# Two graph-plus-mixture layers on one core: layer 0's expert tiles in float32 with per-tile weights, x3 in one pass, next norms beside the last tiles

### What does this kernel compute?

```python
x = x + _L0_gnn_ref(_layernorm(x), adj, ...)    # h = x W + b; hp = leaky(adj h); c = sigmoid(gate([x, hp])); c x + (1 - c) hp
x = x + _L0_ffn_ref(_layernorm(x), ...)         # top 2 of 8 experts, 128 -> 256 -> 128, gelu between
x = x + _L1_gnn_ref(_layernorm(x), adj, ...)    # prelu(adj (x W + b))
x = x + _L1_ffn_ref(x, ...)                     # top 2 of 8 experts, layernorm with each expert's scale, 128 -> 512 -> 128
```

### What does the change do?

Layer 0's tiles keep float32: rows arrive as float32, PE turns them in float32, the eviction applies gamma and beta, each product is one float32 matmul, and the split on DVE is gone, as are the preparation of layer 0's float16 weights and the biases' 32 matmuls at the start. The weights of each tile (two loads of 128 KB) are loaded by SP into a ring of 8 and counted on the same semaphore as the tile's rows. In the batches of layer 0, x3 is made as `kb * hp + dif` straight from PSUM, with `dif = ka * n1 + mean` from ACT (`blend`); z is written by ACT straight into the rows to send. The hp rows use three PSUM banks. In layer 1, ln1 no longer waits for the batch before to be combined. The norm's root takes 9 steps in place of 11. Layer 1's first two norms are woven into layer 0's last tiles, five steps a tile.

```diff
+WRING = E
         def arrived(l, i):
-            return 16 * uses(l, i)
+            return 48 * uses(0, i) if l == 0 else 48 * uses(1, i) - 32 * (i // ZRING + 1)
...
+            def load_tile_weights(i, e):
+                if i >= WRING:
+                    sp.wait_ge(LY[0].yT_ps, i - WRING + 1)
+                for w, src in ((w1f, w1_0), (w2f, w2_0)):
+                    sp.dma_start(w[:, i % WRING, :], src[ds(e, 1), :, :]).then_inc(zr_in[i % ZRING], 16)
...
                     sp.dma_start(zr[i % ZRING], zq[l][ds(row[i % 8], TILE), :].rearrange("(s p) f -> p s f", p=P))\
                         .then_inc(zr_in[i % ZRING], 16)
+                    if l == 0 and i >= ZRING:
+                        k = i - (ZRING - WRING)
+                        if k % 8 == 0:
+                            e = numbers(owner, k, E - 1, mybir.EngineType.SP)
+                        load_tile_weights(k, e[k % 8])
...
             def ln1(l, n):
                 y, j = LY[l], n % 2
-                if n >= 2:
-                    act.wait_ge(y.cmb, CMB_ALL[l] * (n - 2) + CMB_USED[l])
+                if l == 0 and n >= 2:
+                    act.wait_ge(y.blend, T * (n - 1))
...
+            def blend(n):
+                y = LY[0]
+                act.wait_ge(y.cmb, CMB_ALL[0] * n + CMB_KA)
+                for t in range(T):
+                    act.activation(dif[:, t, :], n1[n % 2][:, t, :], ACT.Identity, bias=means[:, n % 4, t:t + 1],
+                                   scale=ka[:, t:t + 1]).then_inc(y.blend, 1)
...
                     for c in range(CH[l]):
                         o = hid_ps[k][c // 2][:, 256 * (c % 2):256 * (c % 2) + 256]
+                        if l == 0:
+                            ins = pe.matmul(o, w1f[:, i % WRING, c * P:c * P + P], zTe[k], start=True, stop=True)
+                            continue
...
                         if l == 0:
-                            cmb.put(tt_(dif[:, a:c, :], n1[j][:, a:c, :], ps[:, :, 0:D], ALU.subtract))
-                            cmb.put(tt_(x3[j][:, a:c, :], xin[k][:, a:c, :], ps[:, :, 0:D], ALU.add))
                             cmb.put(tt_(gl[:, a:c], h[j][:, a:c, D], ps[:, :, D], ALU.add))
-                            cmb.put(V.tensor_copy(lgb[:, a:c, :], ps[:, :, D + 1:W]))
...
-                    for t in range(T):
-                        cmb.put(V.scalar_tensor_tensor(out=x3[j][:, t, :], in0=dif[:, t, :], scalar=gc[:, t:t + 1],
-                                                       in1=x3[j][:, t, :], op0=ALU.mult, op1=ALU.add))
+                    for g, (a, c) in enumerate(GROUPS):
+                        for t in range(a, c):
+                            dve.wait_ge(y.blend, T * b + t + 1)
+                            cmb.put(V.scalar_tensor_tensor(out=x3[j][:, t, :], in0=rows_of(g)[:, t - a, 0:D],
+                                                           scalar=kb[:, t:t + 1], in1=dif[:, t, :],
+                                                           op0=ALU.mult, op1=ALU.add))
...
                 def rows(b):
-                    dve.wait_ge(y.zhi, b + 1)
-                    yield from zl.link(tt_(zrow16[j][:, :, 0, D:2 * D], z[:, :, :], zrow16[j][:, :, 0, 0:D], ALU.subtract))
+                    if l == 0:
+                        dve.wait_ge(y.norm[1], b + 1)
...
-                    if i >= 1:
+                    if l == 1 and i >= 1:
                         split(i - 1)
...
-                    for _ in range(BESIDE):
+                    for _ in range(BESIDE[0]):
                         next(beside, None)
+                    for _ in range(BESIDE[1] if i >= NEXT_X else 0):
+                        next(ahead, None)
-                    if l == 0 and i in NEXT_LN:
-                        first_norm(1, NEXT_LN.index(i))
```

More of the change, by code:

```diff
@@ L69 @@
 GROUPS = ((0, 3), (3, 6), (6, 8))
-NEWTON, ROOT_GUESS = 3, float(0x5F3759DF)
+ROOT_GUESS, ROOT_A, ROOT_B, ROOT_C = float(0x5F1FFFF9), 0.703952253 * 2.38924456, 0.703952253, 0.375
 BN1_ALL = (T, T + 2)
 Y_ADDED = 2
[L75 to L78, removed]
+NRM_RATE = (17, 18)
+NRM_ALL = tuple(k + 2 for k in NRM_RATE)
+CMB_GATE, CMB_KA, CMB_ALL = 3, 7, (10 + T, 7)
+R1_GAP, R1_ALL = (12, 10), (17, 15)
 R2_BASE, R2_ALL = 6, 10
-ZL_ALL = 4
-NPREP = 18
+ZL_ALL = (3, 4)
+NPREP = 17
 NPREP_ALL = NPREP + 8
@@ L174, in __init__ @@
                 piece = lambda a, b: alias(adjs[l], a, b)
-                self.h32 = [piece(1024 * i, 1024 * i + 1024) for i in range(2)]
+                self.h32 = [piece(1024 * i, 1024 * i + 1024) for i in range(2)] if l else \
+                           [piece(512 * i, 512 * i + 512) for i in range(4)]
                 self.h16 = [piece(2048 + 1024 * i, 3072 + 1024 * i).bitcast(f16).rearrange("p (k n) -> p k n", k=2)
@@ L180, in __init__ @@
                            + [alias(dif, 256 * i, 256 * i + 256) for i in range(4)]]
-                self.zTe = [piece(7168 + 256 * i, 7424 + 256 * i).bitcast(f16) for i in range(2)]
+                self.zTe = [piece(7168 + 256 * i, 7424 + 256 * i) for i in range(2)]
+                if l == 1:
+                    self.zTe = [a.bitcast(f16) for a in self.zTe]
                 self.yT = [piece(7680 + 256 * i, 7936 + 256 * i) for i in range(2)]
@@ L203, in moe_gnn @@
         acc, trb, hb, pb = bank[0:2], bank[2:4], bank[4:6], bank[6:8]
-        zt_ps = [a[:, 0:256].bitcast(f16) for a in trb]
+        zt_ps = [[a[:, 0:256] for a in trb], [a[:, 0:256].bitcast(f16) for a in trb]]
         hid_ps = [[bank[0], bank[1]], [bank[4], bank[5]]]
         yT_ps, y_ps = pb[0], pb[1]
-        b1_ps = [bank[7], bank[1]]
+        hpb = [pb[0], pb[1], trb[1]]
+        b1_ps = bank[1]
         s_par, s_prep, s_prepT, s_early, s_late, s_tabe, s_tabc = (
@@ L226, in __init__ @@
                     s("h_ready"), s("h_done"), s("acc_ready"), s("acc_done"))
-                self.hT_ready, self.hp_ready, self.gate_e = s("hT_ready"), s("hp_ready"), s("gate_e")
+                self.hT_ready = s("hT_ready")
+                self.hp_ready, self.gate_e, self.blend = s("hp_ready"), s("gate_e"), s("blend")
                 self.x3_stored, self.zhi = [s("x3_st0"), s("x3_st1")], s("zhi")
@@ L314, in load_rows @@
                     sp.wait_ge(y.cmb, CMB_ALL[l] * (b - XRING + 1))
-                if b == XRING - 1:
-                    sp.wait_ge(y.w_lo, 2 * E if l == 0 else E)
-                    sp.wait_ge(y.b1_ps, E if l == 0 else E // 2)
+                if l == 1 and b == XRING - 1:
+                    sp.wait_ge(y.w_lo, E)
+                    sp.wait_ge(y.b1_ps, E // 2)
                 src = x_v if l == 0 else xs_v[0]
@@ L395, in experts @@
                 sp.wait_ge(s_early, 2 * (l + 1))
+                if l == 0:
+                    e = numbers(owner, 0, E - 1, mybir.EngineType.SP)
+                    for i in range(WRING):
+                        load_tile_weights(i, e[i])
                 for j in range(2):
@@ L450, in experts @@
                             load_last(*divmod(k, 2))
+                if l == 0:
+                    for k in range(NTILES - (ZRING - WRING), NTILES):
+                        if k % 8 == 0:
+                            e = numbers(owner, k, E - 1, mybir.EngineType.SP)
+                        load_tile_weights(k, e[k % 8])
             for l in range(2):
@@ L489, in t1_evac @@
                     act.wait_ge(y.t1_ready, 2 * n + hf + 1)
-                    act.activation(n1T[:, 512 * hf:512 * hf + 512], trb[hf][:, :], ACT.Copy).then_inc(y.t1_done, 1)
+                    act.activation(n1T[:, 512 * hf:512 * hf + 512], trb[0][:, :], ACT.Copy).then_inc(y.t1_done, 1)
             def ln2(l, n):
                 y = LY[l]
-                if n >= 1:
-                    act.wait_ge(y.zl, ZL_ALL * n)
-                normalise(y, 1, n, z, x3[n % 2])
+                if l == 1:
+                    if n >= 1:
+                        act.wait_ge(y.zl, ZL_ALL[l] * n)
+                    normalise(y, 1, n, z, x3[n % 2])
+                else:
+                    if n >= 2:
+                        act.wait_ge(y.scat[n % 2], sent(n - 2))
+                    normalise(y, 1, n, zrow[n % 2][:, :, 0, 0:D], x3[n % 2])
             def high_parts(l, n):
@@ L525, in routing_exp, with weight_hi @@
                 act.activation(rt_e[:, :], rt_d[:, :], ACT.Exp).then_inc(y.rt_e, 1)
[L527 to L536, removed]
+            def weight_hi(e, k):
+                dst, scale = (w1q, g64[:, e:e + 1]) if k == 0 else (w2q, WSCALE)
+                act.activation(dst[:, e, 0, :], wst[e][:, k, :], ACT.Copy, scale=scale).then_inc(LY[1].w_hi, 1)
             def pads(l):
@@ L548, in graph @@
                 if l == 0:
-                    weights_hi(0, 0)
-                    weights_hi(0, 1)
                     ln1(0, 1)
-                    weights_done(0, E)
                 else:
-                    weights_done(1, E // 2)
+                    weights_done(E // 2)
+                    ln1(1, 1)
```

(161 more changed lines are left out.)

136 lines of the change are left out of this document (65 added, 71 removed).

### Where does the old version spend its time?

One profiled execution on the slowest core, in us unless ns is written; L12 is line 12 of the kernel. 1 busy time (PEld: TensorE's weight loads), 2 busy tenths in 40 slices (PEclk: granted clock), 3 DMA queues, 4 the chain that ended last, 5 costly groups with the idle time before them and its releaser, 6 DMA issues.

```text
span 912.1 us, 17527 instructions
## 1 busy us (share of the span) xinstructions
PE 721.9 (79%) x4806; PEld 517.2 (57%) x4806; DVE 743.3 (81%) x2388; ACT 425.7 (47%) x985; POOL 576.5 (63%) x544
## 2 busy tenths in 40 slices
PE   3988899873667788945988888886688999999950
PEld 3554455442555576834544444543477889998840
DVE  6599999988967669878668888767897899998885
ACT  4244444424444446534425444434555666666630
POOL 0007777776777777775403666667777777777771
PEclk9999999975989989987999999987799999999995
DMA  9676776552135677852497889625113454445727
GB/s 346 240 300 244 273 273 242 232 140 70 46 100 151 173 207 249 248 169 64 156 408 292 303 310 319 228 75 167 48 47 104 129 158 144 134 136 172 232 90 288
DMA packets 97898, 175.69 MB, mean 193 GB/s; under 512 B 14288, under 2 KB 60368, under 8 KB 97808
## 3 DMA queue, kind: packets, MB, share of 16 engines
q1 hardware_dynamic: 79376, 134.71, 45.2%
q0 software_dynamic: 17280, 35.69, 11.3%
q10 hardware_dynamic: 1152, 4.19, 1.2%
HBM read 122.30 MB, written 52.23 MB: 191 GB/s over the span
## 4 chain that ended last, share of the span: by engine, by line
POOL 33%; DVE 28%; PE 16%; issue 13%; DMA 5%; ACT 4%; SPq 0%; POOLq 0%; ACTq 0%; DVEq 0%
POOL yq L1331 28%; PE bank L673 9%; POOL zq L1320 6%; ACT n L471 2%; PE bank L657 2%; DVE st L966 2%; DVE xin L964 2%; DVE zrow L1110 2%; PE bank L689 2%; DMA yq<-adj,zrb 2%; DVE h L997 1%; DVE x L1101 1%; DVE zrow L1111 1%; PE bank L714 1%; DVE ln_t L887 1%
## 5 line engine op out<-in xcount | busy, mean ns | idle before, releaser
L1320 POOL DMA_INDIRECT zq<-zrow,idx x256 | 263.8, 1030 | 222.2 <-DVE idx L1063 145.4
L673 PE MATMUL bank<-adj,h 128*128 128x512 f32 x512 | 244.9, 620 | 1.1 <-DVE h L997 1.1
L591 ACT ACTIVATE adj<-bank,b1tab 128x256 f32<-128x256 f32 x426 | 170.8, 472 | 124.0 <-PE bank L786 102.2
L1331 POOL DMA_INDIRECT yq<-adj,zrb x144 | 158.3, 1100 | 50.2 <-issue 42.7
L786 PE MATMUL bank<-adj,w1mem 128*128 128x256 f16 x1278 | 170.0, 280 | 18.7 <-DVE adj L1256 18.5
L1331 POOL DMA_INDIRECT yq<-dif,zrb x140 | 154.2, 1102 | 44.4 <-issue 40.9
L795 PE MATMUL bank<-adj,w2mem 128*128 128x256 f16 x1278 | 165.8, 276 | 1.2 <-DVE adj L1265 1.1
L673 PEld LDWEIGHTS bank<-adj,h 128*128 128x128 f32 x512 | 97.2, 202 | 96.3 <-issue 87.6
L786 PEld LDWEIGHTS bank<-adj,w1mem 128*128 x1278 | 120.4, 100 | 36.0 <-issue 21.3
L1265 DVE TENSOR_TENSOR adj<-adj 128x512 f16<-128x512 f32 (+1 forms) x142 | 136.7, 962 | 4.9
L795 PEld LDWEIGHTS bank<-adj,w2mem 128*128 x1278 | 125.8, 99 | 17.1 <-issue 2.5
(11 more groups left out here) (202 smaller groups left out, 799.5 us busy)
## 6 DMA issues: line engine op xcount, KB each, us to landing
adj<-in_adj_dram SPq DMA_DIRECT2D x60, 1024.0 KB, 10.8
zrb<-zq SPq DMA_DIRECT2D x142, 130.0 KB, 2.5
yin<-yq SPq DMA_DIRECT2D x18, 512.0 KB, 7.0
xs<-x SPq DMA_DIRECT2D x16, 512.0 KB, 3.3
xin<-xs SPq DMA_DIRECT2D x12, 512.0 KB, 5.0
adj<-yq SPq DMA_DIRECT2D x10, 512.0 KB, 6.0
xin<-in_x_dram SPq DMA_DIRECT2D x8, 512.0 KB, 5.1
zq<-zrow,idx POOLq DMA_INDIRECT x256, 3.1
```

Of the source, the lines that this page charges most:

```text
L591: ins = act.activation(stage[l].h32[k][:, 256 * c:256 * c + 256], hid_ps[k][c // 2][:, 256 * (c % 2):256 * (c % 2) + 256], ACT.Gelu, bias= ...
L673: ins = pe.matmul(acc[hf][:, :], h[j][:, t, 0:D], adjs[(b + l) % 2][:, t, 512 * hf:512 * hf + 512], start=(t == 0), stop=(t == T - 1))
L1320: pool.indirect_dma_start(out=zq[l], out_offset=bass.IndirectOffsetOnAxis(ap=idx[b % 2][:, t, k:k + 1], axis=0), in_=zrow[b % 2][:, t, k, ...
L1331: pool.indirect_dma_start(out=yq[l], out_offset=bass.IndirectOffsetOnAxis(ap=zr[i % ZRING][:, s, D:D + 1].bitcast(u32), axis=0), in_=stage ...
```

### How long did it take before?

| quantity | value |
| --- | --- |
| time, median of 3 | 914.1 us (914.01 to 916.4) |
| profiled execution: time, span | 914.26 us, 912.1 us |
| PE, DVE, ACT, POOL busy | 79%, 81%, 47%, 63% of the span |
| 100 to 160 us (layer 0's batches): PE, DVE busy | 52.27, 55.67 of 60 us |
| 290 to 350 us (layer 0's tiles): PE, DVE, POOL busy, DMA share | 47.97, 43.32, 45.95 of 60 us, 0.67 |
| 350 to 420 us (the same): PE, DVE, POOL busy, DMA share | 54.25, 59.06, 52.13 of 70 us, 0.70 |
| 470 to 540 us (layer 1's batches): PE, DVE busy | 61.10, 58.41 of 70 us |
| f32 matmul records, 128x512 (two for each matmul) | 512, 244.9 us busy |
| f16 matmul records, 128x256 (up) | 1278, 170.0 us busy |
| granted PE clock | 0.914 of full |

### What happened to the run time?

Change in run time: +1.9%.

The changed kernel takes 933.8 us (926.1 to 936.5, four runs) where the kernel before takes 914.1 us (912.7 to 916.4, four runs): a ratio of 1.019, 95% interval 1.015 to 1.023. The forecast was 906 us, faster; it is slower by 1.9%. The profiled span is 934.7 us after 912.1 us.

What follows compares the result with a forecast made beforehand. The prediction took PE to bound layer 0's batches and the weight ring its tiles. It summed 914 - 21.5 (earlier first scatter) + 25 (layer 0's tiles) - 11 (layer 1's batches) = 906 us, between 884 and 930 us.

Steps and rivals of the forecast that it cites:

- The limit in layer 0's tiles: Layer 0's tiles: the ring of eight replaces POOL as limit, 3.1 us a tile on average, 216 us, 25 us more.
- The named way to slower: Layer 0's tiles: loaded DMA queues make the round 15 us over 45 tiles, the stage 50 us longer: 932 us; slower 0.30.
- the gains elsewhere: Outside layer 0's tiles: first scatter about 21.5 us earlier, and 11 us saved over seven of layer 1's batches.
- PE then sets the period, at about 21 us: Layer 0's batches: DVE loses passes, so PE sets the period, about 21 us after 23.1; 15 us saved over seven batches.
- the start: Before layer 0's batches: the weights' preparation and 32 matmuls go, saving 5 us.
- the tail: The tail, counted with the start and layer 0's batches before POOL's first scatter: 1.5 us saved.
- Layer 1's batches: Layer 1's batches: ln1, 2.79 us in the chain, is freed of its wait; 11 us saved over seven batches.
- Layer 1's tiles stayed as they were: Layer 1's tiles: no change in time.
- float32 costs PE little: Layer 0's tiles: float32 raises PE's cost to about 2.7 us a tile, from 2.4.
- the norms beside the last tiles: Layer 1's norms beside layer 0's last tiles: their cost is inside the 25 us added to that stage.

### Why was the prediction wrong?

The forecast was 906 us, faster; measured were 933.8 us, slower by 1.9%. The main cause of the loss is the order in which SP issues the weights of layer 0's tiles: a tile's two loads stand behind the wait for the landed scatter of the tile eight before it. The stage of layer 0's tiles grew from 192.3 to 231.8 us. With the same loads issued four steps earlier, and nothing else changed, it took 187.4 us and the kernel 889.2 us, 0.972 of the kernel before (0.969 to 0.976). Of some 30 us by which the profiled execution (936.5 us) missed the forecast, 14.5 lie in layer 0's tiles, 10.7 before them and 4.5 in layer 1's batches.

- **The limit in layer 0's tiles was seen, its size was not.** The forecast said that a ring of eight makes four tiles take one round of scatter, landing, loads and turn, 11.2 us or 2.8 us a tile, and took 3.1 us a tile to allow for load on the queues: 25 us more. (It put 216 us into its sum; 3.1 us for each of 71 tiles would be 220.) The stage took 231.8 us for 71 tiles, 3.26 us a tile, and 39.5 us more. The failed terms are the landing of the scatter, and the issue and landing of the loads. The scatter was put at 2.25 us in the round; in the chain it averaged 4.2 us over eleven. Issue and landing of the loads were put at 3.4 us; landing alone averaged 3.5 us over twelve, and SP took between 1.2 and 4.2 us before it, 1.8 on average, since each step issues rows and weights and sometimes reads a table. Two terms were too high: in a round read in full, one scatter with its issue, 1.26 us, is on the path and not two (2.5), and turn to eviction takes 2.5 us, not 3. With these sizes a round is 13.3 us; four tiles took 13.1 on average. The trace of the kernel before already had the landing: of the four in the chain of this stage three took 4.26 to 5.73 us, and only the last, with the stage done, took 2.25. Two of the three (start us, us, what):

```profile
322.55 4.29 DMA yq<-adj,zrb
...
384.21 5.73 DMA yq<-adj,zrb
```

The Trainium skill, "DMA: Bandwidth & Descriptors", section "Anatomy of one DMA — SWDGE (gpsimd) path", puts a transfer at a fixed 2.0 us, most of it the receipt of the write, plus its bytes at 436 GB/s. The quiet scatter of 64 KB at 2.25 us agrees (2.15 us by that sum, an estimate); under load the trace decides, at 4.2 us.

- **The named way to slower gave a time near the measured one, partly by luck.** The forecast's 932 us assumed 3.75 us a tile over 45 tiles, 50 us in all, and the gains elsewhere in full, 32.5 us. The stage lost 39.5 us, and the gains were 16.8. That the loaded queues were the danger was half right: with an eighth of the bytes in the same order the stage was still 212.0 us, 2.99 us a tile and about 20 us over the kernel before; the other 20 us of the loss is bytes that lengthen a round (one profile of each; by the medians of the runs the bytes are 16.9 us). With the loads issued earlier the bytes made no difference, 187.4 us with all and 187.3 us with an eighth.

- **"PE then sets the period, at about 21 us" failed in layer 0's batches.** DVE did lose its work, 55.67 to 47.28 of 60 us. But the blend went to ACT, in front of the passes that normalise the next batch (ln1), and PE's next turn waits for ln1: two rows of eight passes, 3.2 us each. The period fell from 23.1 to 22.3 us. With the blend as one plain copy of 1.06 us it fell to 20.4 us, with PE busy 95%; that variant, run once, also leaves out the blend's scale and bias. So from POOL's sending of the first batch's rows to that of the last's 6.4 us were gained, where 15 were forecast, and the first scatter came 10.8 us earlier, where 21.5 was forecast, the start and the tail included. The start is the part that varies: 2.9 us earlier here and 5.0 to 5.3 us, the forecast's 5, in three profiles with changed weight loads and the same code up to there; these had the first scatter 12.3 to 13.0 us earlier, and still only 6.2 to 6.4 us from the batches. In the last three batches POOL's sends stand one behind the other but for one gap of 1.9 us, 16 of 1.26 us or 20.2 us a batch, so at the end POOL and not the shorter work on DVE set the first scatter.

- **Layer 1's batches gained 6.5 us, forecast 11.** The wait of ln1 did leave the chain, but the period fell by 1.0 us, from 23.7 to 22.8 us (mean of six between sends). By the waits view PE then waits for hT, the activated rows that DVE makes: 15.0 us of such waits from 480 to 640 us, 9.8 us in the kernel before from 455 to 630 us. No run tests this step.

- **Layer 1's tiles stayed as they were**, 232.8 and 233.3 us to the end, as forecast. That float32 costs PE little also held: PE was busy 140.8 us in the stage before and 161.4 us with the loads issued earlier, 0.29 us more a tile where 0.3 was forecast, and POOL set the pace. What the norms beside the last tiles cost by themselves no run shows.

### What carries over to other kernels?

A load inherits every wait that stands before it in its issuing engine's program. Before adding loads to a ring, write down for each one which wait precedes it, and count the tiles of slack that remain: here one index, four steps, was worth 44.6 us of 933.8. The bytes cost nothing that shows once the loads were early, and 16.9 us while they were late. Size a landing from the rows of the loaded stretch, not from one in a quiet queue. When work moves from a full engine to an idle one, ask whether it lands in front of something that the next stage waits for; ACT was busy 26 of 60 us before the change and still became the chain.

### What did the runs show of the hardware?

- With the loads issued earlier the DMA share rose to 0.96 (301 GB/s) from 290 to 350 us, and POOL made as many scatters, 47, as at a share of 0.67 in the kernel before; the share alone told nothing of the cost.
- A weight load of 16 KB took 2.8 us to land in the chain, one of 128 KB 3.5 us: an eighth of the bytes saved a fifth of the wait. The queues were also less loaded then (DMA share 0.62 against 0.76 from 242 to 427 us).
- Eight ACT passes of 128 columns with scale and bias took 3.2 us, one plain copy of 1,024 columns 1.06 us. The Trainium skill, "VectorE: DVE Perf Modes", section "The TRN2 errata — SBUF-src ops pay a fixed extra latency per instruction", says that ScalarE pays a fixed extra cost on each instruction that reads SBUF; the rows agree in direction, though part of the difference may be the scale and the bias, which no run separates.
